# An attention and QLoRA kernel: VectorE takes over one half of each weight block's dequantisation, in slots used in place

## The edit

GpSimd dequantises only the first half of each block (h = 0). The second half is dequantised by VectorE in one instruction, (code - 7.5) * scale, and the missing factor 1/7.5 is applied in the addition of the low-rank product that follows. Codes and results share their bytes: `qa` and `fa` are the same memory, and so are `qb` and `fb`, each with a pair of slots used by alternate blocks. The second half's scales have two slots, the first half's one. Because of the shared slots, the codes of block k + 1 are requested only when VectorE has finished block k - 1. Three of the next block's requests stand ahead of the wait for GpSimd's own product; the fourth, the first half's scales, stands behind it.

```diff
@@ -266,9 +269,10 @@
 
         hTfA, RK0 = views([("hTfA", 4096, F32)], [("RK0", 8192, BF16)])
         RK = [RK0] + [EO(nc.sbuf_tensor("RK%d" % c, [128, 8192], BF16)) for c in range(1, NG - 1)]
-        hTbA, hTbB, qwt, tw0, tw1, sct, wst0, wst1, RK7 = views(
+        hTbA, hTbB, qa, qb, fa, fb, scb, wst0, wst1, RK7 = views(
             [("hTbA", 4096, BF16), ("hTbB", 4096, BF16)],
-            [("qwt", 1024, I32), ("tw0", 512, F32), ("tw1", 512, F32), ("sct", 1024, F32), ("wst0", 1024, BF16), ("wst1", 1024, BF16)],
+            [("qa", 1024, I32), ("qb", 1024, I32)],
+            [("fa", 1024, F32), ("fb", 1024, F32), ("scb", 1024, F32), ("wst0", 1024, BF16), ("wst1", 1024, BF16)],
             [("RK7", 8192, BF16)])
         RK.append(RK7)
         yA, loA, xtA, osum, MM = views([("yA", 4096, F32)], [("loA", 4096, BF16), ("xtA", 2048, F32)],
...
@@ -480,13 +483,14 @@
             def _(g):
                 def load_q(k, h):
                     l, j = layer(k), k % NJ
-                    g.dma_start(out=sl(qwt, h, 512), in_=qwT_h[l, j * 128:(j + 1) * 128, h * 512:(h + 1) * 512]
-                                ).then_inc(d_qw[h], 16)
+                    g.dma_start(out=sl((qa, qb)[h], k % 2, 512), in_=qwT_h[l, j * 128:(j + 1) * 128, h * 512:(h + 1) * 512]
+                                ).then_inc((d_qa, d_qb)[h][k % 2], 16)
 
                 def load_s(k, h):
                     l, j = layer(k), k % NJ
-                    g.dma_start(out=sl(sct, h, 512), in_=scT_h[l, j * 8:(j + 1) * 8, h * 512:(h + 1) * 512]
-                                .unsqueeze(1).broadcast_to([8, 16, 512])).then_inc(d_sc[h], 16)
+                    g.dma_start(out=(sl(scb, k % 2, 512) if h else sca[:]),
+                                in_=scT_h[l, j * 8:(j + 1) * 8, h * 512:(h + 1) * 512]
+                                .unsqueeze(1).broadcast_to([8, 16, 512])).then_inc(d_sb[k % 2] if h else d_sa, 16)
 
                 def store_w(k):
                     g.wait_ge(v_ws, k + 1)
@@ -501,36 +505,35 @@
                                     in_=lbT_h[l][:, h * 512:(h + 1) * 512]).then_inc(d_lab[p % 2], 16)
 
                 g.wait_ge(p_av, final[NS - 2] + 1)
-                for h in range(2):
-                    load_q(0, h)
-                    load_s(0, h)
+                load_q(0, 0)
+                load_s(0, 0)
+                load_q(0, 1)
+                load_s(0, 1)
                 load_lab(0)
                 load_lab(1)
+                load_q(1, 0)
+                load_q(1, 1)
+                load_s(1, 1)
                 for k in range(NL * NJ):
-                    for h in range(2):
-
-                        u = 2 * k + h
-                        th = TW[u % 3][:]
-                        if u >= 3:
-                            k3, h3 = divmod(u - 3, 2)
-                            if not centred(k3):
-                                g.wait_ge(v_pq, pq_lw[k3, h3] + 1)
-                            elif h3:
-                                g.wait_ge(v_ws, k3 + 1)
-                            else:
-                                g.wait_ge(v_cen, ncen[k3] + 1)
-                        g.wait_ge(d_qw[h], 16 * (k + 1))
-                        g.tensor_scalar(out=th, in0=sl(qwt, h, 512), scalar1=1.0 / 7.5, scalar2=-1.0, op0=ALU.mult,
-                                        op1=ALU.add).then_inc(g_tw, 1)
-                        if k and h and k <= STORED:
-                            store_w(k - 1)
-                        g.wait_ge(d_sc[h], 16 * (k + 1))
-                        g.wait_ge(g_tw, 2 * u + 1)
-                        g.tensor_tensor(out=th, in0=th, in1=sl(sct, h, 512), op=ALU.mult).then_inc(g_tw, 1)
+                    th = sl(fa, k % 2, 512)
+                    g.wait_ge(d_qa[k % 2], 16 * (k // 2 + 1))
+                    g.tensor_scalar(out=th, in0=sl(qa, k % 2, 512), scalar1=1.0 / 7.5, scalar2=-1.0, op0=ALU.mult,
+                                    op1=ALU.add).then_inc(g_tw, 1)
+                    if k:
+                        g.wait_ge(v_ws, k)
                         if k + 1 < NL * NJ:
-                            load_q(k + 1, h)
-                            g.wait_ge(g_tw, 2 * u + 2)
-                            load_s(k + 1, h)
+                            load_q(k + 1, 0)
+                    g.wait_ge(d_sa, 16 * (k + 1))
+                    g.wait_ge(g_tw, 2 * k + 1)
+                    g.tensor_tensor(out=th, in0=th, in1=sca[:], op=ALU.mult).then_inc(g_tw, 1)
+                    if k and k + 1 < NL * NJ:
+                        load_q(k + 1, 1)
+                        load_s(k + 1, 1)
+                    if k + 1 < NL * NJ:
+                        g.wait_ge(g_tw, 2 * k + 2)
+                        load_s(k + 1, 0)
+                    if k and k <= STORED:
+                        store_w(k - 1)
                     if k and k % NJ == 0 and k // NJ + 1 < NL:
                         g.wait_ge(p_pq, pq_lw[k - 1, 1] + 1)
                         load_lab(k // NJ + 1)
@@ -1025,13 +1028,21 @@
                                         scalar2=col(rs2, n), op0=ALU.subtract, op1=ALU.mult).then_inc(v_x2n, 1)
                     if s in prep_at:
                         k = prep_at[s]
+                        v.wait_ge(d_qb[k % 2], 16 * (k // 2 + 1))
+                        v.wait_ge(d_sb[k % 2], 16 * (k // 2 + 1))
+                        v.scalar_tensor_tensor(out=sl(fb, k % 2, 512), in0=sl(qb, k % 2, 512), scalar=7.5,
+                                               in1=sl(scb, k % 2, 512), op0=ALU.subtract, op1=ALU.mult
+                                               ).then_inc(v_q, 1)
                         for h in range(2):
                             u = pq_lw[k, h]
-                            th = TW[(2 * k + h) % 3][:]
-                            v.wait_ge(g_tw, 4 * k + 2 * h + 2)
+                            th = sl((fa, fb)[h], k % 2, 512)
+                            if h == 0:
+                                v.wait_ge(g_tw, 2 * k + 2)
+                            else:
+                                v.wait_ge(v_q, k + 1)
                             v.wait_ge(p_pq, u + 1)
                             if centred(k):
-                                v.scalar_tensor_tensor(out=th, in0=th, scalar=1.0, in1=pq_bank(u),
+                                v.scalar_tensor_tensor(out=th, in0=th, scalar=(1.0, 1.0 / 7.5)[h], in1=pq_bank(u),
                                                        op0=ALU.mult, op1=ALU.add,
                                                        accum_out=wsum[:, 2 * (k % 2) + h:2 * (k % 2) + h + 1]
                                                        ).then_inc(v_pq, 1)
@@ -1039,7 +1050,7 @@
                                 if h == 0:
                                     home_free(k)
                                 v.scalar_tensor_tensor(out=weight_home(k, h), in0=th,
-                                                       scalar=1.0, in1=pq_bank(u),
+                                                       scalar=(1.0, 1.0 / 7.5)[h], in1=pq_bank(u),
                                                        op0=ALU.mult, op1=ALU.add).then_inc(v_pq, 1)
                         if centred(k):
                             v.wait_ge(v_pq, pq_lw[k, 1] + 1)
@@ -1049,7 +1060,7 @@
                             v.wait_ge(v_mw, ncen[k] + 1)
                             home_free(k)
                             for h in range(2):
-                                v.tensor_scalar(out=weight_home(k, h), in0=TW[(2 * k + h) % 3][:],
+                                v.tensor_scalar(out=weight_home(k, h), in0=sl((fa, fb)[h], k % 2, 512),
                                                 scalar1=nmw[:, k % 2:k % 2 + 1], scalar2=None,
                                                 op0=ALU.add).then_inc((v_cen, v_ws)[h], 1)
                         else:
```

More of the change, by code:

```diff
@@ L206, in build @@
         d_h0 = [sem("d_h0%d" % i) for i in range(2)]
-        d_qw = [sem("d_qw%d" % i) for i in range(2)]
-        d_sc = [sem("d_sc%d" % i) for i in range(2)]
+        d_qa = [sem("d_qa%d" % i) for i in range(2)]
+        d_qb = [sem("d_qb%d" % i) for i in range(2)]
+        d_sa = sem("d_sa")
+        d_sb = [sem("d_sb%d" % i) for i in range(2)]
         d_lab = [sem("d_lab%d" % i) for i in range(2)]
@@ L218, in build @@
             "v_b1", "v_nm", "v_er", "v_s1", "v_x2", "v_s2", "v_x2n"))
+        v_q = sem("v_q")
         v_wv, v_mw, v_cen, v_ws, v_om = (sem(n) for n in ("v_wv", "v_mw", "v_cen", "v_ws", "v_om"))
@@ L288, in build @@
                                    [("x2nT", 2048, BF16)])
-        lab, tw2, qS, maskn, rsum, mx, xtD = views(
-            [("lab", 1536, BF16), ("tw2", 512, F32), ("qS", 1024, BF16), ("maskn", 128, BF16),
+        lab, sca, qS, maskn, rsum, mx, xtD = views(
+            [("lab", 1536, BF16), ("sca", 512, F32), ("qS", 1024, BF16), ("maskn", 128, BF16),
              ("rsum", 8 * NJ, F32), ("mx", 2 * NJ, F32)],
@@ L294, in build @@
         wbf = (wst0, wst1)
```

(1 more changed line is left out.)

## The program it belongs to

```python
# per batch element, x is [4096, 1024]
x = x + _layernorm(_L0_attn_ref(_layernorm(x), Wq, Wk, Wv, Wo))      # causal attention
x = x + _layernorm(_L0_ffn_ref(_layernorm(x), qweights, scales, biases, lora_a, lora_b, ...))

# the FFN: 3 blocks of two linear layers, 6 quantised weights of 1024 x 1024, int32 codes 0..15
def _dequant(q, scale):
    w = q.astype(float32) / 7.5 - 1.0
    return w * jnp.repeat(scale, 16, axis=1)
def _qlora_linear(x, q, scale, bias, la, lb):
    w = _dequant(q, scale)
    base = einsum('btd,od->bto', x, w) + bias
    return base + einsum('btr,or->bto', einsum('btd,rd->btr', x, la), lb)
for blk in range(3):
    y = _qlora_linear(h, i0); y = _layernorm(y); y = gelu(y)
    y = _qlora_linear(y, i1); h = y + h
```

## Where the time went without the edit

| what | value |
|---|---|
| median of 3 runs | 1665.94 us |
| profiled execution, its time and span of the slowest core | 1663.72 us, 1662.2 us |
| spans of the 8 cores | 1648.4 to 1662.2 us |
| granted clock of the 8 cores | 0.991 to 0.996 |
| PE, DVE, ACT, POOL busy over the span | 95%, 61%, 47%, 36% |
| PE / DVE / POOL busy, 500 to 600 us | 94.68 / 69.59 / 75.11 us |
| PE / DVE / POOL busy, 600 to 700 us | 95.63 / 69.18 / 73.97 us |
| PE / DVE / POOL busy, 700 to 800 us | 100.00 / 65.52 / 71.94 us |
| PE / DVE / POOL busy, 800 to 900 us | 82.21 / 68.84 / 36.30 us |
| codes (qwt), from request to landing, median | 4.7 us |
| scales (sct), from request to landing, median | 5.7 us |

### Profiler output for the unedited kernel

How to read it: one execution, slowest core, us unless ns; L and a number is a source line. 1 busy time by engine, 2 the same in 40 slices (tenths; PEclk the granted TensorE clock), 3 DMA queues, 4 the chain that set the end, 5 groups by cost and what they waited for, 6 DMA issues and landing times.

```text
span 1662.2 us, 29035 instructions; the slowest of 8 cores (1648.4 to 1662.2 us)
## 1 busy us (share of the span) xinstructions
PE 1574.0 (95%) x8816; PEld 764.5 (46%) x8816; DVE 1008.7 (61%) x1833; ACT 778.3 (47%) x1333; POOL 603.7 (36%) x692
## 2 busy tenths in 40 slices
PE   5999999999999999999978999999999999999997
PEld 2554455555554444444433444444444444444444
DVE  3775633546666757857765464853575643954658
ACT  4571404434442443434354454554554554554545
POOL 0000000004776877877514344053332353143440
PEclk9999999999999999999989999999999999999999
DMA  7693200215775785757465000500006000230004
GB/s 245 194 266 84 89 1 14 77 51 144 217 217 174 221 223 162 193 167 194 151 201 166 29 26 6 186 39 1 26 27 202 1 26 0 100 130 1 26 24 155
DMA packets 65477, 185.15 MB, mean 111 GB/s; under 512 B 14512, under 2 KB 14896, under 8 KB 65328
## 3 DMA queue, kind: packets, MB, share of 16 engines
q1 hardware_dynamic: 36144, 108.66, 20.3%
q0 software_dynamic: 24576, 57.87, 12.9%
q10 hardware_dynamic: 4608, 16.78, 3.2%
HBM read 136.17 MB, written 48.23 MB: 111 GB/s over the span
## 4 chain that ended last, share of the span: by engine, by line
PE 61%; DVE 14%; DMA 10%; issue 8%; POOL 4%; ACT 2%; DVEq 1%; SPq 0%; POOLq 0%; ACTq 0%
PE PQf L794 11%; DMA sct<-scT 7%; PE AV L712 6%; PE AV L640 6%; PE PQf L815 6%; PE AV L794 6%; PE PQf L675 4%; PE AV L675 4%; PE AV L815 3%; PE AV L770 2%; PE AV L665 2%; POOL tw L529 2%; DVE xr L1082 2%; PE PQf L665 2%; DVE bn L874 2%
## 5 line engine op out<-in xcount | busy, mean ns | idle before, releaser
L712 PE MATMUL AV<-RK,ptr 128*128 128x512 bf16 x1056 | 254.0, 382 | 1.4 <-ACT xr L1283 1.4
L554 POOL TENSOR_TENSOR gTA<-yA 128x512 bf16<-128x512 f32 x96 | 102.7, 1072 | 341.5 <-ACT yA L1241 341.5
L1275 ACT COPY ptr<-PT 128x512 bf16<-128x512 bf16 (+3 forms) x144 | 78.8, 547 | 269.9 <-PE PT L701 269.7
L483 POOL DMA_DIRECT2D qwt<-qwT x96 | 58.9, 613 | 391.0 <-PE AV L712 391.0
L554 POOL TENSOR_TENSOR gTB<-xr 128x512 bf16<-128x512 f32 x96 | 122.1, 1283 | 96.0 <-DVE xr L1073 91.1
L529 POOL TENSOR_TENSOR tw<-tw,sct 128x512 f32<-128x512 f32 x96 | 127.2, 1325 | 49.9 <-DMA sct<-scT 42.4
L712 PEld LDWEIGHTS AV<-RK,ptr 128*128 128x128 bf16 x1056 | 97.8, 98 | 95.0 <-issue 4.4
L1073 DVE TENSOR_SCALAR xr<-PQf,b1c 128x512 f32<-128x512 f32 x64 | 47.6, 743 | 132.8 <-PE PQf L794 132.8
L675 PE MATMUL PQf<-RK,qT 128*128 128x512 bf16 (+2 forms) x528 | 122.7, 375 | 0.9 <-DVE qT L970 0.9
L794 PE MATMUL PQf<-hTbA,RK 128*128 128x512 bf16 x512 | 121.5, 383 | 0.0
L794 PE MATMUL PQf<-hTbB,RK 128*128 128x512 bf16 x512 | 120.9, 379 | 0.0
(11 more groups left out here) (198 smaller groups left out, 2986.7 us busy)
## 6 DMA issues: line engine op xcount, KB each, us to landing
qwt<-qwT POOLq DMA_DIRECT2D x96, 256.0 KB, 4.7
sct<-scT POOLq DMA_DIRECT2D x96, 256.0 KB, 5.7
xr<-x ACTq DMA_DIRECT2D x32, 512.0 KB, 5.2
xr<-x SPq DMA_DIRECT2D x32, 512.0 KB, 5.6
x2s<-xr SPq DMA_DIRECT2D x32, 512.0 KB, 4.7
h0s<-x2nT SPq DMA_DIRECT2D x32, 256.0 KB, 5.5
xtD<-x2s SPq DMA_DIRECT2D x16, 512.0 KB, 5.4
out<-hTfA SPq DMA_DIRECT2D x16, 512.0 KB, 5.9
```

The source lines that it names most:

```text
L554: g.tensor_tensor(out=sl(gT[e], m, 512), in0=ya, in1=ya, op=ALU.mult).then_inc(g_sq, 1)
L712: mm = t.matmul(AV1[:, h * 512:(h + 1) * 512], lhsT=ptr[:, (k % 2) * 512 + b * 128:(k % 2) * 512 + (b + 1) * 128], rhs=val(c, b, h), start ...
L1275: a.copy(out=ptr[:, (k % 2) * 512:(k % 2) * 512 + w * 128], in_=PT[y % 2][:, 0:w * 128]).then_inc(a_pt, 1)
```

## Measured

New time over old: 1.0249, so slower.

The kernel after the change takes 1707.3 us (median of 4) against 1665.4 us of the kernel before in the same session, a ratio of 1.0249 with a 95% interval of 1.0228 to 1.0269. In some executions of any kernel here the cores of one die show a lower granted clock and run some per cent longer; the ratios leave these out. The predicted 1665 us, with 1656 to 1675 us as its range, missed it by 42 us.

A forecast was written before the change was run, and what follows sets the result against it. The prediction took TensorE as the pace until 800 us and VectorE from about 810 us. It summed 1665.9 us, less 3 us of TensorE's waits, plus 2 us of late VectorE loss, to 1665 us, range 1656 to 1675 us.

The forecast's parts named there:

- GpSimd's loop over the one scale slot: GpSimd's remaining cycle: landing 5.7 us, product 1.3 us, two requests ahead, about 8.4 us, so no further effect.
- the 8.0 us of two attention steps: Time set beside GpSimd's remaining cycle of about 8.4 us, which was called close to it and under the 9.4 us mean block.
- GpSimd's 42.4 us of waits for scales: GpSimd's waiting for scales in the kernel before; most of it was counted as removed.
- GpSimd off the path: GpSimd matters only where VectorE waits for its product: 18.1 + 15.4 us in 15 waits of up to 4.6 us.
- VectorE's added work: 48 passes of 683 ns, 33 us, mostly in VectorE's slack; loss put at 2 us, in the last six or so centred blocks.
- 3 us of gain: Time expected back from TensorE's 8.8 us of waits for score evictions, held back by VectorE waiting for GpSimd.
- VectorE's subtracting pass: In the late blocks, this 842 ns pass was to return part of the added time, as GpSimd's work beside it is halved.
- The strongest way to slower: Late blocks become wholly VectorE's; the last ends about 8 us later through added passes and single-slot waits, giving 1674 us.

## Afterwards

### Why the prediction was wrong

**The main cause.** The change left the first half's scales one slot and put that slot's refill last: behind the product, and behind the requests for the second half's codes and scales. The kernel before had one slot for each half too, but only one request stood between product and refill: product 1.3, request 0.6 and landing 5.7 us, or 7.6 us. After the change, from one product to the next that is the product (1.4 us), two requests (1.2 us) and a landing (6.5 us in the median), 9.1 us, and 9.73 us in the block read off the chain. VectorE, which had finished a block every 8.2 us between two projections of queries, then finished one every 9.2 us, and with its one stream it held TensorE back: TensorE's waits for VectorE from 400 to 900 us rose from 17.0 to 46.9 us. With those two requests moved ahead of the product and nothing else changed, the kernel took 1666.0 us instead of 1707.3 (ratio to the kernel before 1.0003), and GpSimd's wait for scales fell from 154.0 to 51.5 us. With VectorE's added pass left out instead, it still took 1700.2 us.

**The step that failed.** The prediction set GpSimd's loop over the one scale slot at about 8.4 us (its terms, 5.7, 1.3 and two requests of 0.6 us, add up to 8.2), called it close to the 8.0 us of two attention steps but under 9.4 us, the mean time of a block, and concluded that "it gives nothing further". It also counted most of GpSimd's 42.4 us of waits for scales as removed; they became 154.0 us. Two things were off in the loop.

- The size. It took the landing time of the kernel before, 5.7 us. With three requests sent within 2 us, the last of them, this one, took 6.5 us. Sent first or alone behind the product it took 5.4 us. The loop was 9.1 to 9.7 us, not 8.4.
- The yardstick. The mean of 9.4 us contains the projections of a new query group, in which TensorE works for about 15 us (615.8 to 631.0 us in the trace before) and no block is due. Between those a block came every 8.2 us. GpSimd cannot use the pauses to work ahead by more than one block, as its next product stands behind a request that waits until VectorE has finished the block before. So a loop longer than this loses on most blocks. The number to compare with was the 8.0 us, which the prediction had in the same sentence. Its own 8.4 us was already above it.

**The late second half.** The prediction had no term for VectorE waiting for the second half's codes and scales. They have two slots, but the next block's were requested only one block ahead, behind a product that was itself held up. VectorE waited 38.9 us for these scales in 20 waits. With the first half's scales requested first and these still behind the product, 12 us of the loss stayed (1677.5 us); with them ahead, none.

**GpSimd off the path.** The prediction said that GpSimd is off the path except where VectorE waits for it. The chain of the kernel before already held 7% of the span in scales landing for GpSimd's products, and 45.6% of the stretch from 600 to 630 us. What mattered on its queue was the requests, not its arithmetic: the change halved the products, and the scales' landing rose to 13% of the span.

**VectorE's added work.** It was priced at 33 us of busy time and a net loss of 2 us. It was 37.6 us (784 ns each, not 683), and it costs 9.5 us of the kernel's time where the requests are early (1656.4 us without the pass). Put into the kernel before, behind GpSimd's second product, a pass of this size cost 17 us, and TensorE's waits for VectorE rose from 17.0 to 30.7 us. So VectorE's slack of some 30% does not swallow work. By which waits the 9.5 us arise is not shown: TensorE's waits for VectorE were 15.0 us with the pass and 12.5 us without it.

**Luck in the number.** On the other side, the kernel with early requests and without the pass is 9 us faster than the kernel before, where the prediction had 3 us of gain. The cost of 9.5 us and the gain of 9 us cancel, and that is why the kernel with early requests lands at 1666.0 us, near the predicted 1665 us: the two terms were each too small, and their nearness is luck. That the gain comes from the halved GpSimd work is argued, not shown, but one part of it is plainly seen: VectorE's subtracting pass, which the prediction expected to speed up, fell from 842 ns to 602 ns for the first halves and 500 ns for the second.

The new pass shows how the two engines disturb each other. It takes 676 ns at the least and 1794 ns at the most, and the five that took over 1 us all ran beside a GpSimd instruction that computes. The longest began with the product, which took its usual time (start us, us):

```profile
682.51 1.26 POOL L528 TENSOR_TENSOR fa<-fa,sca 128x512 f32<-128x512 f32 x1 [2.87 <-DMA sca<-scT]
682.52 1.79 DVE L1033 SCALAR_TENSOR_TENSOR fb<-qb,scb 128x512 f32<-128x512 int32 x1
```

The Trainium skill, "SBUF — State Buffer", section "Who interferes with whom", says that a VectorE instruction with two SBUF inputs contends with a GpSimd instruction that reads SBUF. These rows agree: both of the pass's inputs lie in SBUF, and so do the product's.

**The strongest way to slower** that the prediction named had both actors in it, the VectorE passes and the single slot, but placed them in the last blocks at 8 us. The loss spread over the whole of the preparation, about 0.9 us on each of 48 blocks (44.5 / 48).

### What to carry to other kernels

A buffer with one slot makes a loop of its own: use, request, landing, use. Add up that loop with every request that stands ahead of its own in the queue, and compare it with the time in which the consumer comes back between its pauses, not with the mean over all. A request that waits for nothing new should stand ahead of the instruction that waits for a transfer; two slots hide little of the landing if the request is issued late.

### What the runs showed of the hardware

- The landing time of a request goes with its place among those sent together. With the three requests behind the product in another order and nothing else changed, the 256 KB of scales that had landed in 6.5 us as the third landed in 5.4 us as the first, and the codes that had landed in 4.6 us as the first landed in 6.5 us as the second. The Trainium skill, "DMA: Bandwidth & Descriptors", section "Anatomy of one DMA — SWDGE (gpsimd) path", gives about 2.0 us plus the bytes divided by 436e3 for a DMA from GpSimd, an estimate of 2.6 us for this one. No median in these traces comes near (4.2 to 7.2 us, with the DMA engines some 60 to 70% busy); here the measured time decides.
- A DMA request that follows a GpSimd product in its queue starts at the product's end (607.63 us against 607.68 us), and each takes about 0.6 us of the queue. Requests behind a product are not hidden under it.
- Waiting for the product's own completion before a request costs 0.57 us where nothing else stands between (25.1 us over 44 waits with the early requests).
- TensorE's stalls cost more than their own length. In the kernel after it stood still for much of 675 to 680 us (2.15 us busy), waiting for VectorE; from 680 to 685 us its granted clock was 0.66, so part of that stretch ran at the lower level of 1.2 GHz, and a group of eight 128x512 matmuls took 2.96 us, where it took 1.89 us at 1.00. From 600 to 700 us the granted clock was 0.95, and 1.00 in the kernel before: so by these two clocks an estimate of at most 5 us (0.05 of 100 us) of the loss.
